# A hardware loop over pairs of batches written out as sixteen batches in a straight line

### What does this kernel compute?

```python
h = jnp.maximum(_layernorm(x, axis=-1), 0.0)
q = (h @ Wq + bq).reshape(b, n, H, HD)      # k and v likewise
scores = jnp.einsum('bqhd,bkhd->bhqk', q, k) / jnp.sqrt(jnp.float32(HD))
scores = scores + (1.0 - adj)[None, None, :, :] * -1000000000.0
attn = jax.nn.softmax(scores, axis=-1)
out = jnp.einsum('bhqk,bkhd->bqhd', attn, v).reshape(b, n, d)
return x + out @ Wo + bo
```

### What does the change do?

The two helpers that call a slot for every batch no longer use a loop register. Every slot is called with a Python number, so each engine's program holds sixteen batches one behind the other and every wait compares with a constant. The last two batches still load no x. The conditions of the form `not isinstance(b, int) or b > 0` now see integers for all b.

```diff
-        def slots(eng, slot):
-
-            slot(0, 0, True, False)
-            with eng.Fori(0, NB // 2 - 1) as i:
-                slot(i * 2 + 1, 1, False, False)
-                slot(i * 2 + 2, 0, False, False)
-            slot(NB - 1, 1, False, True)
-
-        def slots_with_x(eng, slot):
-
-            slot(0, 0, True, False, True)
-            with eng.Fori(0, NB // 2 - 2) as i:
-                slot(i * 2 + 1, 1, False, False, True)
-                slot(i * 2 + 2, 0, False, False, True)
-            slot(NB - 3, 1, False, False, True)
-            slot(NB - 2, 0, False, False, False)
-            slot(NB - 1, 1, False, True, False)
+        def slots(slot):
+
+            for b in range(NB):
+                slot(b, b % 2, b == 0, b == NB - 1)
+
+        def slots_with_x(slot):
+
+            for b in range(NB):
+                slot(b, b % 2, b == 0, b == NB - 1, b < NB - 2)
...
-            slots(pe, slot)
+            slots(slot)
```

More of the change, by code:

```diff
@@ L258, in _ @@
             stack_half(0, 0, 1)
-            slots_with_x(sp, slot)
+            slots_with_x(slot)
             store(NB - 1, 1, 0)
@@ L320, in _ @@
             add_bias(0, 0)
-            slots_with_x(pool, slot)
+            slots_with_x(slot)
         @block.scalar
@@ L404, in _ @@
                 exponentials(0, 0, u)
-            slots(act, slot)
+            slots(slot)
             take_recipT(NB - 1, 1, False)
@@ L598, in _ @@
             split_weights(3, w_o, 1)
-            slots_with_x(dve, slot)
+            slots_with_x(slot)
             dve.wait_ge(recipT_made, NB * 2)
```

### What does the profiler show before the change?

One profiled execution on the slowest core, in us unless ns is written; L12 is line 12 of the kernel. 1 busy time (PEld: TensorE's weight loads), 2 busy tenths in 40 slices (PEclk: granted clock), 3 DMA queues, 4 the chain that ended last, 5 costly groups with the idle time before them and its releaser, 6 DMA issues.

```text
span 757.6 us, 21087 instructions
## 1 busy us (share of the span) xinstructions
PE 728.6 (96%) x6080; PEld 560.1 (74%) x6080; DVE 608.9 (80%) x1650; ACT 641.3 (85%) x1539; POOL 178.3 (24%) x147
## 2 busy tenths in 40 slices
PE   7899999989999899998999999998999989999997
PEld 7667777767777677776777777776777777777775
DVE  5888878878788788877889778886888868797875
ACT  2698989879898798987899788997988979888995
POOL 1213222132411223221232311324122232121300
PEclk9999999999999999999999999999999999999999
DMA  6764466544466454566445565454565444655520
GB/s 208 173 150 117 99 161 141 138 109 109 126 141 161 106 122 109 128 163 143 106 113 129 132 142 139 107 130 114 131 145 133 116 111 117 168 112 118 133 59 29
DMA packets 48283, 96.36 MB, mean 127 GB/s; under 512 B 9872, under 2 KB 11152, under 8 KB 48016
## 3 DMA queue, kind: packets, MB, share of 16 engines
q1 hardware_dynamic: 47168, 93.36, 50.9%
q10 hardware_dynamic: 976, 1.31, 0.6%
HBM read 19.14 MB, written 8.39 MB: 36 GB/s over the span
## 4 chain that ended last, share of the span: by engine, by line
PE 88%; issue 5%; ACT 4%; DVE 1%; DMA 1%; POOL 0%; DVEq 0%; ACTq 0%; POOLq 0%
PE ps_turned L665 30%; PE ps_mixed L682 16%; PE ps_scores L649 15%; PE ps_misc L705 12%; PE ps_misc L716 11%; ACT probs L333 2%; PE ps_misc L698 2%; PE ps_misc L691 2%; ACT probsT L343 1%; DMA x_in<-in_x_dram 1%; DVE masked L453 0%; PE ps_scores L821 0%; PE ps_scores L644 0%; PE ps_scores L682 0%; PE ps_misc L849 0%
## 5 line engine op out<-in xcount | busy, mean ns | idle before, releaser
L453 DVE CUSTOM_DVE_ANT_0 masked<-ps_scores,mask 128x512 f32<-128x512 f32 x512 | 347.1, 685 | 129.2 <-PE ps_scores L649 85.2
L333 ACT ACTIVATE probs<-masked,negmax 128x512 f32<-128x512 f32 x512 | 371.6, 727 | 43.6 <-DVE negmax L453 26.0
L665 PE MATMUL ps_turned<-ident,probs 128*128 128x128 f32 x2048 | 319.4, 279 | 6.6 <-ACT probsT L343 5.8
L665 PEld LDWEIGHTS ps_turned<-ident,probs 128*128 128x128 f32 x2048 | 246.0, 142 | 103.1 <-issue 53.4
L343 ACT COPY probsT<-ps_turned 128x512 f32<-128x512 f32 x384 | 223.0, 581 | 48.6 <-PE ps_turned L665 46.4
L649 PE MATMUL ps_scores<-stack 128*128 128x512 f32 x508 | 218.2, 429 | 13.8 <-issue 12.9
L682 PE MATMUL ps_mixed<-probsT,v 128*32 128x256 f32 x2016 | 134.9, 385 | 0.0
L294 POOL TENSOR_TENSOR attnT<-attn_full,attnT 128x512 fp32r<-128x512 f32 x31 | 40.1, 1294 | 319.5 <-DVE attnT L511 319.5
L649 PEld LDWEIGHTS ps_scores<-stack 128*128 128x128 f32 x508 | 97.2, 191 | 23.6 <-issue 14.8
L333 ACT ACTIVATION_READ_ACCUMULATOR probs<-masked,negmax 128x1 f32 x512 | 99.7, 195 | 0.0
L286 POOL TENSOR_TENSOR split<-full,split 128x512 fp32r<-128x512 f32 x60 | 78.4, 1317 | 69.7 <-DVE split L479 69.7
(11 more groups left out here) (57 smaller groups left out, 498.5 us busy)
## 6 DMA issues: line engine op xcount, KB each, us to landing
stack<-split SPq DMA_DIRECT2D x512, 128.0 KB, 2.4
x_in<-in_x_dram SPq DMA_DIRECT2D x16, 512.0 KB, 3.3
residual<-in_x_dram SPq DMA_DIRECT2D x16, 512.0 KB, 3.3
out_dram<-residual SPq DMA_DIRECT2D x32, 256.0 KB, 2.9
probsT<-in_adj_dram ACTq DMA_DIRECT2D x1, 1024.0 KB, 9.4
probsT<-in_L_gnn_Wq_dram SPq DMA_DIRECT2D x1, 256.0 KB, 4.6
probsT<-in_L_gnn_Wk_dram SPq DMA_DIRECT2D x1, 256.0 KB, 7.0
probsT<-in_L_gnn_Wv_dram SPq DMA_DIRECT2D x1, 256.0 KB, 4.9
```

What stands on the lines that cost most here:

```text
L333: act.activation(probs[:, w % RING], masked[:, w % RING], ACT.Exp, scale=-1.0, bias=negmax[:, w:w + 1], accum_out=sums[:, par, w:w + 1]).t ...
L453: dve.tensor_tensor_reduce(out=masked[:, w % RING], in0=ps_scores[:, w % SCORE_BANKS], in1=mask[:, r], scale=-1.0, scalar=HUGE, op0=ALU.ad ...
L665: last = pe.transpose(ps_turned[:, u % 2, k], probs[:, u % RING, k * P:k * P + P], ident[:])
```

### What were the times without the change?

| what | value |
|---|---|
| time, median of 3 runs | 756.45 us (756.43 to 756.62) |
| span of the profiled execution | 757.6 us |
| that execution's instructions | 21087 |
| TensorE busy (matmuls) | 728.6 us, 96% |
| TensorE weight loads | 560.1 us, 74% |
| ScalarE busy | 641.3 us, 85% |
| VectorE busy | 608.9 us, 80% |
| GpSimd busy | 178.3 us, 24% |
| chain that ended last | PE 88%, issue 5%, ACT 4%, DVE 1%, DMA 1% |
| DMA queues that carry instructions, q8 and q14 | 67 and 72 packets, 1.10 and 0.59 MB, 0.7% and 0.2% of 16 engines |

### What happened to the run time?

Change in run time: -2.6%.

The straight kernel takes 736.82 us (735.96 to 737.56, 4 runs); the kernel before took 756.54 us beside it (756.43 to 756.72). The ratio is 0.9737, 95% interval 0.9712 to 0.9762: 19.7 us less.

What follows compares the result with a forecast made beforehand. The prediction took TensorE to bound the kernel: 756.45 us less 12.9 us of pauses and 6.6 us of lower clock behind them gives 737.0 us, with a range of 733.0 to 743.0.

Steps and rivals of the forecast that it cites:

- The pauses are worth 12.9 us: TensorE idles six times ahead of a score matmul, at the loop's jumps back: 12.9 us, all on the path.
- The lower clock behind a pause: TensorE's granted clock drops behind five of the six pauses, costing 6.0 to 8.3 us, say 6.6.
- Constant waits: Waits against constants take register work away in the loop body; priced at nothing because TensorE is full.
- The rival: Code fetching causes pauses at 15 batch borders, nine more of about 2.15 + 1.3 us: 787 us; chance of slower 0.04.
- nothing but its own work or its own pauses sets the end: In the batch ahead of the second pause, TensorE is busy 43.77 of 43.80 us, so it alone bounds the kernel.

### Why was the prediction right, and where one of its steps was not?

The main cause of the 19.7 us: a jump back in a long hardware loop stops the engine that makes it, TensorE for about 2 us, six times in the run. TensorE, which has no spare time, stands still for 12.9 us in all, and its granted clock falls from 1.00 to 0.50, the lower of its two levels (1.2 of 2.4 GHz), behind five of the six pauses, about another 6.8 us. Without jumps these waits of 12.9 us are gone, TensorE is busy for 717.8 instead of 728.6 us, and the kernel takes 736.8 instead of 756.5 us.

- **The pauses are worth 12.9 us, all of it on the path: right.** They vanish from TensorE's waits, and no other of its waits grows by more than 0.5 us. They belong to the jump back: entering and leaving the loop shows no pause, and with a body of four batches, so that TensorE jumps back twice, there are two pauses (2.00 and 2.21 us) and the kernel takes 744.0 us, 0.9853 of the time before.
- **The lower clock behind a pause, sized at 6.6 us: right, the exact size with luck.** By the times it was 19.7 - 12.9 = 6.8 us, within the 6.0 to 8.3 that was given, and 7.1 by the traces, in which the five passes of two batches behind such a pause took 89.71 to 90.21 us and the same five of the straight kernel 88.33 to 88.69. A kernel without a jump in which TensorE waited at the same six borders, 11.3 us in all, showed the clock of 0.50 behind three of them, so the standing still is enough to lower the clock. That the sum came within 0.2 us is luck: five pauses of six were counted in one execution, and the loss changes from one execution to the next. Over 35 executions of the kernel before, the time goes from 752.7 us at a mean granted clock of 0.995 to 759.8 at 0.984. A straight line through them, an estimate, meets full clock at 750.2 us, 13.4 above the straight kernel: about what the pauses alone cost.
- **Constant waits priced at nothing: right.** With waits against register values kept in 12 of 14 batches and two jumps left, the ratio was 0.9853 (0.9820 to 0.9887). Jumps alone call for 743.4 / 756.5 = 0.9827, inside; waits alone for 0.9963, outside. Where TensorE alone kept the loop, its passes of two batches at full clock lasted 88.24 to 88.36 us without the pause, no longer than the 88.33 to 88.69 of the straight kernel.
- **The rival, that fetching code causes the pause and straight code meets one at each of 15 borders, 787 us: it did not come.** Straight code has no such pause, and its instruction queues even carry less, 97 packets instead of 139. That a fetch goes with the pause is another matter, and the traces speak for it (below).
- **That, as TensorE is busy for 43.77 of 43.80 us between two pauses, nothing but its own work or its own pauses sets the end: this step failed.** The rows are true of the kernel before, but they do not make TensorE's own jumps the whole cause, and the number came out only because the change wrote out all engines at once. With TensorE alone written out the ratio to the kernel before was 1.0069 (1.0043 to 1.0095), with nothing gained; with TensorE alone looping it was 0.9984, with ScalarE alone looping 0.9972, with VectorE, GpSimd and SyncE looping 1.0032. Each of these sets of loops brings back the loss, and by the widest of the intervals (from 0.9935) at most a quarter of the gain is left. In the kernel before, the pauses of the engines lie over each other: at one border TensorE stood still from 251.22 to 253.25 us, ScalarE from 251.37 to 253.63, VectorE from 251.95 to 254.46. So TensorE's waits named TensorE itself, and hid that ScalarE's and VectorE's pauses stood right behind. With TensorE alone written out, ScalarE stood for 2.44 us behind a jump, and TensorE waited for it 1.71 + 0.79 us a few tiles later.

What fills the pause is not shown as firmly. TensorE's branch back took 3.55 to 3.94 us at each of the six jumps, and each pause is what is left of it when the matmuls ahead are done, 1.62 us less. The warm-up loops, four matmuls to a pass, jump back eleven times, with branches of at most 0.24 us and no idle time between their matmuls, so a jump as such costs little. At each of the six long branches one packet of 16 KB of TensorE's instructions starts 1.0 to 1.6 us after the branch and has landed 2.0 to 2.5 us after it, and the branch ends 1.4 to 1.6 us after that. In the kernel before, the three branches whose packet landed last, 2.4 to 2.5 us after their start, took 3.92 to 3.94 us, the three others 3.55 to 3.68. The same holds for the six jumps with TensorE alone looping and for the two with a body of four batches, and none of these packets moves during the warm-up loops. With TensorE alone looping, the six jumps bring 17 more such packets (67 instead of 50) than straight code. With TensorE alone written out, two packets of the other engines' instruction queue move within ScalarE's pause of 2.44 us. That fits code that has to be fetched again when the target lies far back.

The Trainium skill names such a stall (Runtime: NRT & Kernel Launch, section Instruction fetch mechanics): a taken branch whose target is not among the pages held makes the engine fetch that page by DMA before it goes on. The trace agrees, with one packet inside each of these fourteen long branches, the shortest of them 3.43 us, and none in the short ones. Yet no run changed the fetch by itself, and what fills the 1.4 to 1.6 us between the packet and the end of the branch stays open.

### What carries over to other kernels?

Count the jumps back of a long hardware loop, on the engine that has no spare time and on those that feed it: here each cost about 3.3 us (19.7 / 6), two thirds as a pause and one third as a lower clock behind it. Write out the loops of all busy engines or lengthen all their bodies. TensorE or ScalarE looping alone, or VectorE with the two lighter engines, was enough to keep the loss, as the pause was longer than the slack that the buffers gave. When an idle row names an engine's own issue, look whether the others stand still in the same stretch, for pauses that overlap hide each other.

### What did the hardware show that was not expected?

- A pause of about 2 us was enough for TensorE's granted clock to fall from 1.00 to 0.50: behind five of six jumps before, and behind three of six pauses without a jump (those of 2.00, 2.20 and 2.29 us, not those of 1.57, 1.57 and 1.68). Pauses of the same length also passed without it (2.32 us in the kernel before; 2.01 and 2.02 us with TensorE alone looping). In the profile with two jumps, both followed by the lower clock, the span was (742.2 - 735.2) / 2 = 3.5 us longer per jump, of which the pauses are 2.1.
- Not every engine pays for the jump. In the kernel before, GpSimd and SyncE went on to their next instruction 0.25 us or less after the branch back, where ScalarE took 2.6 to 2.8 us and VectorE 2.8 to 3.2. No run let either of the two lighter engines loop alone.
- The clock at the start differs between executions, though the change does not touch TensorE's program there. In the eight profiles the first turned tile came at 24.66 to 24.87 us where the first 14 us had a clock of 1.00 (five of them), and at 26.45 to 26.81 us where it was 0.88 to 0.90 (three), about 2 us later. Two profiles' spans cannot be compared to better than that.
